# Sums of squares of the up and gate weights taken piece by piece as the pieces land, and the order of the middle stage rewritten

## The chip, the cores and the metric

The program runs on the 8 cores of one Trainium2 chip. Each core takes 512 tokens of one of four sequences (two cores to a sequence, the second of which recomputes what it needs of the first half), and no core sends anything to another. The metric is the device time of the slowest core, in microseconds (us). A core has five engines with instruction queues of their own: TensorE (PE, matmuls; its weight loads are shown as PEld), VectorE (DVE), ScalarE (ACT), GpSimd (POOL), and SyncE (SP), which here only issues transfers. Each engine takes its instructions strictly in the order in which they were written, and they meet through semaphores.

## The reference, cut to what matters

A layer norm feeds two branches, whose results are added to the input: a state-space branch (projection, a causal convolution with four taps, silu, a scan over time, a gate, a norm by groups, an output projection), and a mixture of experts with a shared expert.

```python
xn = _layernorm(x, axis=-1)
x = x + attn(xn) + ffn(xn)
# attn: zxbcdt = (xn @ W_in + b_in) * mup_vector
#       xBC = silu(conv(xBC) + conv_b); dt = softplus(dt + dt_bias); a = exp(dt * -exp(A_log))
#       states = associative_scan(a, dt * x * B); y = states . C + D_param * x
#       y = group_rmsnorm(y * silu(z)) * norm_w; y @ W_out + b_out
# ffn:  sh = (silu(g) * u) @ Ws_down, scaled by sigmoid; top 2 of 8 experts by the router's softmax
```

## The kernel before

All weights arrive as 32-bit floats and are turned on the chip into pairs of 16-bit floats, a high part and a low part, so that each product is made of three 16-bit matmuls (lines 611, 612, 613: high by high, high by low, low by high). Before a weight matrix is split it is scaled by a power of two, which comes from the largest column norm. The sum of squares behind that norm is made on PE: `gram` (line 661) multiplies each block of 128 columns by itself and adds all of them up in one PSUM bank; `norms` takes the diagonal on DVE, `spread` copies it to all rows with one matmul, `scale` reduces it on DVE, asks POOL for a power (`largest`) and gives the scale.

There are four matrices: WX (the input projection, 4 pieces), WGU (the up and gate weights, 4 pieces: the first and last land in the tile `xbc`, the second in `wd_h`, the third in `wd_l`), WDOWN and WZ.

The work falls into a front (loads, layer norm, first splits), a middle stage, a scan over 32 steps, and a tail (second half of the gates, output projection). In the middle stage every engine walks one list, `MAIN`, whose entries are pairs of a name and a number, and each engine picks out its own: 

- `feed p`: PE projects two blocks of 128 channels for the first half of the sequence, ACT copies both out of PSUM twice (lines 1062 and 1063); `conv p`: DVE runs three taps on each (line 1578, six instructions); `silu p`, `turn p` and `states p` carry them on over ACT and PE. `own`, `own conv`, `own silu` are the same for the core's own tokens. Feeds go from 0 to 8, own from 0 to 9.
- `tokens 1`: PE transposes the core's own normed tokens, ACT copies them out; `small` needs these copies.
- `experts n` (n from 0 to 16): PE computes a gate block, an up block (6 matmuls each) and spreads the router weights with one more (line 764); `inner n` multiplies the three on DVE (lines 1675 and 1681); `hidden high n` on ACT and `hidden low n` on POOL split the product; `down n` multiplies by the down weights on PE.
- `high (j, i)` is the high part of piece i by ACT, one instruction; `low (j, i)` its low part by DVE (line 1478). `split (j, i)` and `split low (j, i)` are the same piece done by ACT (two instructions, lines 1033 and 1035) and POOL (line 1287).
- `ends p` and `hidden low n` are POOL's; `after` makes POOL wait until DVE has come to some point.

The PSUM banks are two rings of three. `ring_a` serves projections that ACT reads, `ring_d` what DVE reads; the order of `MAIN` sets which item follows which in a bank, and PE waits for the reader of the item before. Between the marks `two banks` and `three banks` the second ring has two banks, as the third holds the carried state.

In the scan, `diff s` (lines 806 and 807), `carried` (850), `within` (865) and `c_times_b` (798) are PE's, `weigh` and `take_y` (1778) DVE's. The tables `Z_SPLIT_AT`, `Z_AT`, `OUT_NORM_AT`, `TOTAL_AT` and `GATES_AT` say at which of the 32 steps the gate weights are split, the first eight gate blocks are projected, the output weights are scaled, and so on.

## Time and profile before

| | us |
| --- | --- |
| median of 3 runs | 331.41 |
| range of the runs | 330.23 to 348.65 |
| the profiled execution, device time | 331.38 |
| its span on the slowest core (core 1) | 329.6 |
| spans of the eight cores | 324.5 to 329.6 |
| PE busy | 288.9 (88%) |
| DVE busy | 254.0 (77%) |
| ACT busy | 208.3 (63%) |
| POOL busy | 113.6 (34%) |

The span runs from the first to the last instruction of a core; the device time is 1.8 us longer. Times in the profile count from the span's start. Shares of busy time are means over stages that are bound by different engines, so the prediction reads them stretch by stretch.

### The profile page before, as it was taken

Reading aid. Unit: us, or ns where it says so; the run is one execution under the profiler, and the core shown is the slowest. Engines: PE = TensorE matmul, PEld = TensorE weight load, DVE = VectorE, ACT = ScalarE, POOL = GpSimd, SP = SyncE. Lnnn points to the kernel's source line nnn. Section 1 sums busy time; section 2 is a strip of 40 time slices with the busy share of each in tenths; the row PEclk is TensorE's granted clock in tenths of the full one; section 3 lists DMA queues with packets and bytes.
Section 4 is the critical chain, followed back from the end, with each engine's and each line's share of the span. In section 5 each row is a group of like instructions: output and inputs, shape, how many; then the busy total and the mean of one; then the engine's idle time right before and its main releaser. Section 6 shows DMA issues by size and latency. Waiting matters only on the chain. (4 is left out here: it accounts for less than half of the span.)

```text
span 329.6 us, 6343 instructions; the slowest of 8 cores (324.5 to 329.6 us)
## 1 busy us (share of the span) xinstructions
PE 288.9 (88%) x2423; PEld 184.3 (56%) x2423; DVE 254.0 (77%) x468; ACT 208.3 (63%) x388; POOL 113.6 (34%) x120
## 2 busy tenths in 40 slices
PE   0636968976999999999998799999969999899995
PEld 0613953552455554544443355898856786457884
DVE  3079688989996959999999953878998684975443
ACT  1269364858898876998595535657963778963000
POOL 2020030211713324137343125357893660532300
PEclk9969877999799999999999989999997999999999
DMA  7998600000000000010000058106510110000001
GB/s 192 309 333 273 250 0 2 0 1 2 0 2 1 3 0 2 3 64 0 2 0 1 0 96 288 34 4 131 191 33 11 26 34 0 2 0 1 2 0 64
DMA packets 8157, 19.41 MB, mean 59 GB/s; under 512 B 1024, under 2 KB 5728, under 8 KB 7232
## 3 DMA queue, kind: packets, MB, share of 16 engines
q1 hardware_dynamic: 8128, 19.01, 19.3%
q8 instruction: 19, 0.31, 0.4%
q14 instruction: 10, 0.08, 0.1%
HBM read 17.96 MB, written 1.05 MB: 58 GB/s over the span
## 5 line engine op out<-in xcount | busy, mean ns | idle before, releaser
L1578 DVE SCALAR_TENSOR_TENSOR arena<-arena,parm 128x512 f32<-128x512 f32 x45 | 35.5, 836 | 5.3 <-ACT arena L1063 4.4
L611 PE MATMUL bank<-xh,gu_h 128*128 128x512 f16 (+1 forms) x68 | 27.1, 398 | 8.2 <-DVE gu_l L1478 3.1
L1578 DVE SCALAR_TENSOR_TENSOR late<-arena,parm,late 128x512 f32<-128x512 f32 x42 | 29.2, 747 | 0.6 <-ACT late L1063 0.5
L1062 ACT ACTIVATE arena<-bank,ev_bias,ev_scale 128x512 f32<-128x512 f32 x29 | 22.7, 781 | 9.3 <-PE bank L613 5.4
L1004 PE MATMUL bank<-gu_l,xbc 128*128 128x256 f32 x128 | 28.2, 380 | 0.0
L612 PE MATMUL bank<-xl,gu_h 128*128 128x512 f16 (+1 forms) x68 | 27.0, 396 | 0.0
L613 PE MATMUL bank<-xh,gu_l 128*128 128x512 f16 (+1 forms) x68 | 26.8, 394 | 0.0
L1004 PEld LDWEIGHTS bank<-gu_l,xbc 128*128 128x128 f32 x128 | 24.2, 190 | 4.1 <-DVE wd_l L1809 0.8
L1778 DVE SCALAR_TENSOR_TENSOR xbc<-xbc,parm,bank 128x128 f32<-128x128 f32 x64 | 19.2, 343 | 8.7 <-PE bank L865 8.7
L1809 DVE SCALAR_TENSOR_TENSOR wd_l<-bank,gv,wd_l 128x256 f32<-128x256 f32 x32 | 14.0, 480 | 13.7 <-PE bank L1004 12.9
L661 PE MATMUL bank<-xbc 128*128 128x128 bf16 (+1 forms) x110 | 11.7, 274 | 13.5 <-DMA xbc<-w_x 10.8
L1328 POOL TENSOR_TENSOR late<-arena,late 128x512 f16<-128x512 f32 x8 | 11.8, 1474 | 34.0 <-DVE arena L1681 15.1
L1578 DVE SCALAR_TENSOR_TENSOR late<-late,parm 128x512 f32<-128x512 f32 x27 | 22.7, 840 | 0.0
L1337 POOL TENSOR_TENSOR arena<-sc,cf 128x1024 f32<-128x1024 f32 x8 | 15.5, 1948 | 17.0 <-DVE sc L1755 11.5
L611 PE MATMUL bank<-late,wx_h 128*128 128x512 f16 (+1 forms) x40 | 15.2, 388 | 6.8 <-DVE wx_l L1478 4.9
L1204 ACT ACTIVATE late<-bank,da 128x128 f32<-128x128 f32 x64 | 17.7, 408 | 4.6 <-PE bank L807 4.6
L1204 ACT ACTIVATE arena<-bank,da 128x128 f32<-128x128 f32 x64 | 17.8, 393 | 3.8 <-PE bank L807 3.8
L1328 POOL TENSOR_TENSOR arena<-arena 128x512 f16<-128x512 f32 (+1 forms) x9 | 11.8, 1311 | 23.2 <-ACT arena L1126 23.2
L661 PEld LDWEIGHTS bank<-xbc 128*128 128x128 bf16 (+1 forms) x110 | 9.7, 125 | 15.1 <-issue 10.2
L1063 ACT ACTIVATE late<-bank,late 128x512 f32<-128x512 f32 x23 | 18.0, 783 | 0.0
L806 PE MATMUL bank<-cb 128*128 128x128 bf16 x128 | 17.4, 223 | 0.6 <-ACT arena L1204 0.6
L807 PE MATMUL bank<-cumb,cb 96*128 96x128 bf16 x128 | 17.4, 223 | 0.0
(260 smaller groups left out, 801.2 us busy)
## 6 DMA issues: line engine op xcount, KB each, us to landing
xbc<-w_x SPq DMA_DIRECT2D x4, 640.0 KB, 10.2
xbc<-w_down SPq DMA_DIRECT2D x1, 2176.0 KB, 8.9
arena<-c_rows SPq DMA_DIRECT2D x32, 64.0 KB, 2.8
gu_h<-w_z SPq DMA_DIRECT2D x1, 2048.0 KB, 9.7
gu_l<-w_out SPq DMA_DIRECT2D x1, 2048.0 KB, 12.1
xbc<-w_gu SPq DMA_DIRECT2D x1, 1152.0 KB, 23.9
arena<-x SPq DMA_DIRECT2D x2, 512.0 KB, 8.7
xbc<-w_gu SPq DMA_DIRECT2D x1, 1024.0 KB, 15.5
```

The lines of the kernel that those rows point to most:

```text
L611: mm(o, wh, rh, start=start, stop=False)
L612: mm(o, wh, rl, start=False, stop=False)
L613: return mm(o, wl, rh, start=False, stop=stop)
L661: last = mm(b[0:m, 0:m], w, w, start=i == 0 and k == 0, stop=i == PIECES[j] - 1 and k + P >= width, skip_group_check=True)
L806: mm(b[:, span(h)], identb, maskneg, start=True, stop=False, skip_group_check=True)
L1004: last = mm(b[:, j * D:(j + 1) * D], xbc[:, n, span(2 * k + j)], wo[:, n, :], start=n == 2 * g, stop=n == 2 * g + 1)
L1062: fn(u[n % RU][:, TAPS - 1:UW], b[:, :], ACT.Identity, bias=ev_bias[:, j:j + 1], scale=ev_scale[:, j:j + 1])
L1063: ins = fn(acc[n % RACC], b[:, :], ACT.Identity, bias=tap_bias[:, k:k + 1], scale=tap_scale[:, k:k + 1])
L1204: ins = fn(lb[s % 4][:, span(h)], b[:, span(h)], ACT.Exp, bias=da_own[:, q, 4 * g + h:4 * g + h + 1])
L1328: gp.tensor_tensor(hl[f % DOWN_LAG][0:m, :], hin[f % 2][0:m, :], hh[f % DOWN_LAG][0:m, :], ALU.subtract).then_inc(s_hl.sem, 1)
L1578: ins = v.scalar_tensor_tensor(a, uu[:, j:j + TT], w, a, ALU.mult, ALU.add)
L1778: ins = v.scalar_tensor_tensor(xx, xx, d_par[:, n:n + 1], b[:, span(k)], ALU.mult, ALU.add)
```

## The change

The four transfers of WGU each get a semaphore of their own. A new helper, `gram_part`, waits for one piece and adds its blocks to the sum. The list has `gram part` 0, 1 and 2 right behind `feed 0`, then `feed 1`, then `gram`, which now is the last piece alone and signals DVE, and then `tokens 1`. Before, `feed 1` and `tokens 1` came first, and one wait for all four pieces stood ahead of all 66 matmuls.

The rest of `MAIN` is in a new order. What the prediction speaks of:

- `silu 0` moves from ahead of the first scale to behind `hidden high 0`; `experts 1` and `turn 0` come ahead of `feed 2`.
- `take tail` moves ahead of `conv 3`; `silu 2` moves behind `conv 3` and `turn 1`.
- The third piece of WDOWN goes from `high` and `low` (DVE) to `split` and `split low` (POOL).
- `two banks` now stands ahead of `experts 4` (before: ahead of `experts 5`), `three banks` ahead of `experts 12` (before: ahead of `experts 11`).
- `feed 7` moves ahead of `experts 7`; `low (WGU, 3)` moves from ahead of `conv 7` to behind it, and with it `low (WDOWN, 3)` now stands ahead of `conv 8`.
- `sums`, `take sums`, `cum` and `take cum` come earlier; `take cum` now is ahead of `own conv 9`.

In the scan, the first gate blocks are projected one step later (19 for 18), the first split of the gate weights comes one step earlier on ACT (8 for 9, and 9 for 11 on DVE), the output weights are scaled from step 19 (for 17), the two halves of the expert result are turned at steps 7 and 31 (for 5 and 29), and the gates' silu stands at step 30 (for 31, with nothing of ACT's between).

```diff
-Z_GRAM_AT, Z_SCALE_AT, Z_SPLIT_AT = 5, 7, (9, 11, 13, 14)
+Z_GRAM_AT, Z_SCALE_AT, Z_SPLIT_AT = 5, 7, (8, 12, 13, 14)
-OUT_NORM_AT = 17
-TOTAL_AT = {5: 0, 29: 1}
+OUT_NORM_AT = 19
+TOTAL_AT = {7: 0, 31: 1}
-Z_AT = {18: 0, 19: 1, 20: 2, 21: 3, 23: 4, 27: 5, 28: 6, 29: 7}
-GATES_AT = 31
+Z_AT = {19: 0, 20: 1, 21: 2, 22: 3, 23: 4, 27: 5, 28: 6, 29: 7}
+GATES_AT = 30
...
-    ("feed", 0), ("conv", 0), ("feed", 1), ("tokens", 1), ("silu", 0), ("gram", WGU), ("norms", WGU), ("spread", WGU),
+    ("ends", 0), ("conv", 0), ("feed", 0), ("gram part", 0), ("gram part", 1), ("gram part", 2), ("feed", 1),
+    ("gram", WGU), ("tokens", 1), ("norms", WGU), ("spread", WGU), ("conv", 1), ("scale", WGU), ("small", 0),
...
+        s_raw_gu = [sem(f"s_raw_gu{i}") for i in range(PIECES[WGU])]
...
+            gu_landing = []
             for raw_piece, piece in zip(raw_gu, gu_pieces(w_gu)):
-                sp.dma_start(raw_piece, piece).then_inc(s_raw[WGU], 16)
+                sp.dma_start(raw_piece, piece).then_inc(s_raw_gu[len(gu_landing)], 16)
+                gu_landing.append(piece)
...
+            def gram_part(i):
+
+                item = ("gram", WGU)
+                if i == 0 and d_before[item] is not None:
+                    pe.wait_ge(d_done.sem, d_done.at(d_before[item]))
+                pe.wait_ge(s_raw_gu[i], 16)
+                return gram(WGU, d_bank[d_bank_of[item]], [i])
...
+                if what == "gram part":
+                    gram_part(p)
                 if what == "gram":
-                    gram_of_all(p, s_raw[p], 16 * (PIECES[WGU] if p == WGU else 1))
+                    if p == WGU:
+                        gram_part(PIECES[WGU] - 1).then_inc(d_full.sem, 1)
+                    else:
+                        gram_of_all(p, s_raw[p], 16)
```

The lines of the changed file are numbered 4 higher for PE up to `gram`, 12 higher behind it, and 17 higher for ACT, POOL and DVE.

PE at the end of the front, before: the last matmul of `feed 1`, `tokens 1` (L637), the four pieces (L661), `spread` (L672), `small` (L648).

```order
L613 MATMUL bank<-late,wx_l 128x512
L637 MATMUL bank<-cf,arena 128x128 x8
L661 MATMUL bank<-xbc 128x128 x16
L661 MATMUL bank<-wd_h 128x128 x16
L661 MATMUL bank<-wd_l 128x128 x16
L661 MATMUL bank<-xbc 128x128 x18
L672 MATMUL bank<-late,one 128x128
L648 MATMUL bank<-wsm,arena 128x41 x16
```

The same place now, first where three pieces stand between `feed 0` and `feed 1`:

```order
L617 MATMUL bank<-late,wx_l 128x512
L665 MATMUL bank<-xbc 128x128 x16
L665 MATMUL bank<-wd_h 128x128 x16
L665 MATMUL bank<-wd_l 128x128 x16
L615 MATMUL bank<-late,wx_h 128x512
```

and then where the last piece (L665), `tokens 1` (L641), `spread` (L684) and `small` (L652) follow `feed 1`:

```order
L617 MATMUL bank<-late,wx_l 128x512
L665 MATMUL bank<-xbc 128x128 x18
L641 MATMUL bank<-cf,arena 128x128 x8
L684 MATMUL bank<-late,one 128x128
L652 MATMUL bank<-wsm,arena 128x41 x16
```

Three of four pieces have moved ahead of `feed 1`, and `tokens 1` behind the last.

DVE around the third piece of WDOWN, before: `inner 4` (L1675, L1681), `conv 4`, the low part (L1478), the first taps of `conv 5`.

```order
L1675 SCALAR_TENSOR_TENSOR arena<-bank,in_scale,arena 128x512
L1681 TENSOR_TENSOR arena<-arena,bank 128x512
L1578 SCALAR_TENSOR_TENSOR arena<-arena,parm 128x512 x6
L1478 SCALAR_TENSOR_TENSOR wd_l<-xbc,up_s,wd_h 128x1088
L1578 SCALAR_TENSOR_TENSOR arena<-arena,parm 128x512
```

The same place now: `inner 4`, `conv 4`, `inner 5`, the first tap of `conv 5`.

```order
L1692 SCALAR_TENSOR_TENSOR arena<-bank,in_scale,arena 128x512
L1698 TENSOR_TENSOR arena<-arena,bank 128x512
L1595 SCALAR_TENSOR_TENSOR arena<-arena,parm 128x512 x6
L1692 SCALAR_TENSOR_TENSOR arena<-bank,in_scale,arena 128x512
L1698 TENSOR_TENSOR arena<-arena,bank 128x512
L1595 SCALAR_TENSOR_TENSOR arena<-arena,parm 128x512
```

The low part has left DVE; POOL has one instruction of that size more.

DVE in the middle of the stage, before: `conv 6` in one row, `low (WGU, 3)` (L1478), `inner 7`, the six taps of `conv 7` in six rows, `conv 8` in one.

```order
L1578 SCALAR_TENSOR_TENSOR late<-arena,parm,late 128x512 x6
L1478 SCALAR_TENSOR_TENSOR gu_l<-xbc,up_s,gu_h 128x2304
L1675 SCALAR_TENSOR_TENSOR arena<-bank,in_scale,arena 128x512
L1681 TENSOR_TENSOR arena<-arena,bank 128x512
L1578 SCALAR_TENSOR_TENSOR late<-arena,parm,late 128x512
L1578 SCALAR_TENSOR_TENSOR late<-late,parm 128x512
L1578 SCALAR_TENSOR_TENSOR late<-arena,parm,late 128x512
L1578 SCALAR_TENSOR_TENSOR late<-late,parm 128x512
L1578 SCALAR_TENSOR_TENSOR late<-arena,parm,late 128x512
L1578 SCALAR_TENSOR_TENSOR late<-late,parm 128x512
L1578 SCALAR_TENSOR_TENSOR arena<-arena,parm 128x512 x6
```

The same place now: `conv 6` and the first tap of `conv 7` in one row, the other five taps, `inner 7`, both low parts (L1495), `inner 8`.

```order
L1595 SCALAR_TENSOR_TENSOR late<-arena,parm,late 128x512 x7
L1595 SCALAR_TENSOR_TENSOR late<-late,parm 128x512
L1595 SCALAR_TENSOR_TENSOR late<-arena,parm,late 128x512
L1595 SCALAR_TENSOR_TENSOR late<-late,parm 128x512
L1595 SCALAR_TENSOR_TENSOR late<-arena,parm,late 128x512
L1595 SCALAR_TENSOR_TENSOR late<-late,parm 128x512
L1692 SCALAR_TENSOR_TENSOR arena<-bank,in_scale,arena 128x512
L1698 TENSOR_TENSOR arena<-arena,bank 128x512
L1495 SCALAR_TENSOR_TENSOR gu_l<-xbc,up_s,gu_h 128x2304
L1495 SCALAR_TENSOR_TENSOR wd_l<-xbc,up_s,wd_h 128x1088
L1692 SCALAR_TENSOR_TENSOR arena<-bank,in_scale,arena 128x512
L1698 TENSOR_TENSOR arena<-arena,bank 128x512
```

`conv 7` now follows `conv 6` at once, and two low parts and two inners lie between `conv 7` and `conv 8`, where before there was nothing.

## Rows read from the trace of the kernel before

**Rows 1.** Page, head; part 5: group xcount | busy us, mean ns | idle before, releaser.

```profile
span 329.6 us, 6343 instructions; the slowest of 8 cores (324.5 to 329.6 us)
...
L1062 ACT ACTIVATE arena<-bank,ev_bias,ev_scale 128x512 f32<-128x512 f32 x29 | 22.7, 781 | 9.3 <-PE bank L613 5.4
```

**Rows 2.** Windows of core 1: stretch, length, busy us by engine, granted clock, DMA.

```profile
31.20:50.00 18.80, 13.60 (x137) 12.25 (x138) 14.67 (x35) 9.40 (x12) 3.25 (x5) 0.80 0.35 126
...
100.00:125.00 25.00, 24.70 (x256) 13.50 (x255) 17.31 (x23) 20.87 (x34) 8.42 (x12) 1.00 0.01 2
125.00:150.00 25.00, 24.41 (x177) 11.64 (x176) 23.97 (x35) 22.03 (x36) 7.37 (x12) 1.00 0.06 22
```

**Rows 3.** Transfer issues: what, queue, count, KB, us from issue to landing.

```profile
xbc<-w_down SPq DMA_DIRECT2D x1, 2176.0 KB, 8.9
...
xbc<-w_gu SPq DMA_DIRECT2D x1, 1152.0 KB, 23.9
...
wd_l<-w_gu SPq DMA_DIRECT2D x1, 1024.0 KB, 20.5
```

**Rows 4.** Timeline, front: start us, us, engine, line, operation, [idle before <-releaser].

```profile
8.32 0.62 SPq L561 DMA_DIRECT2D wd_l<-w_gu  x1
...
26.62 0.38 PE L611 MATMUL bank<-late,wx_h 128*128 128x512 f16 x1
...
28.99 0.38 PE L613 MATMUL bank<-late,wx_l 128*128 128x512 f16 x1
...
31.20 4.07 DVE L1578 SCALAR_TENSOR_TENSOR arena<-arena,parm 128x512 f32<-128x512 f32 x6
31.38 0.35 SPq L567 DMA_DIRECT2D xbc<-w_down  x1
...
32.97 1.89 PE L661 MATMUL bank<-xbc 128*128 128x128 bf16 x16 [2.65 <-DMA xbc<-w_gu]
...
37.02 1.19 PE L661 MATMUL bank<-xbc 128*128 128x128 bf16 x18
38.25 0.29 DVE L1454 TENSOR_TENSOR late<-bank,cf 128x128 f32<-128x128 f32 x1 [2.98 <-PE bank L661]
...
38.92 3.66 PE L648 MATMUL bank<-wsm,arena 128*128 128x41 f32 x32
```

**Rows 5.** Timeline, PE alone, its waits in the middle stage.

```profile
49.69 0.58 PE L611 MATMUL bank<-xh,gu_h 128*128 128x512 f16 x1 [3.05 <-DVE gu_l L1478]
...
73.93 0.39 PE L611 MATMUL bank<-late,wx_h 128*128 128x512 f16 x1 [1.84 <-ACT out_t L1088]
82.55 0.39 PE L611 MATMUL bank<-xh,gu_h 128*128 128x512 f16 x1 [2.83 <-DVE carrier L1616]
...
175.56 0.39 PE L611 MATMUL bank<-xh,gu_h 128*128 128x512 f16 x1 [1.57 <-DVE arena L1675]
188.98 1.77 PE L817 MATMUL bank<-cf,xbc 128*128 128x128 f32 x8 [2.23 <-DVE cumb L1493]
```

**Rows 6.** Timeline, DVE alone, middle stage.

```profile
90.53 4.96 DVE L1578 SCALAR_TENSOR_TENSOR arena<-arena,parm 128x512 f32<-128x512 f32 x6
95.41 1.34 DVE L1478 SCALAR_TENSOR_TENSOR wd_l<-xbc,up_s,wd_h 128x1088 f16<-128x1088 f32 x1
...
124.03 4.97 DVE L1578 SCALAR_TENSOR_TENSOR arena<-arena,parm 128x512 f32<-128x512 f32 x6 [4.45 <-ACT arena L1063]
```

**Rows 7.** Timeline, POOL alone, middle stage.

```profile
85.48 4.47 POOL L1287 TENSOR_TENSOR wd_l<-xbc,wd_h 128x1088 f16<-128x1088 f32 x2
...
90.71 1.58 POOL L1328 TENSOR_TENSOR late<-arena,late 128x512 f16<-128x512 f32 x1 [0.51 <-ACT late L1126]
```

**Rows 8.** Timeline, ACT alone, middle stage.

```profile
83.81 1.19 ACT L1033 ACTIVATE xbc<-xbc,up_s 128x1088 f32<-128x1088 f32 x1
```

**Rows 9.** Waits of PE, scan and tail: who, line <- releaser: us, times, longest.

```profile
PE bank L611 <- DVE late L1478: 2.3, 1, 2.3
PE bank L850 <- DVE xbc L1778: 0.9, 1, 0.9
```

66 lines of the change are left out of this document (33 added, 33 removed).

## The prediction

> **What bounds the kernel now.** The page's head gives 329.6 us for the slowest core [rows 1], and its busy shares (PE 88%, DVE 77%) are means over stages, so the next view is the windows. In the front (31 to 50 us) PE is busy for 13.6 of 18.8 us and DVE for 14.7 [rows 2]: both wait for each other. From 100 to 125 us PE is busy for 24.7 of 25 us and DVE for only 17.3, and then from 125 to 150 both are full (24.4 and 24.0) [rows 2]. So in the middle stage PE and DVE take turns as the bound, and a microsecond saved on one engine counts only as far as the other one keeps up.
>
> Third, the waits of PE tell what it stands for. Ahead of the first sum of squares it waits 2.65 us for the last piece of the up and gate weights [rows 4]; then 3.05 us for the first low part, 1.84 for ACT's copies of a turned block, 2.83 for DVE's reading of the tail, 1.57 at experts 14, and 2.23 us at 188.98, where the x tokens wait for DVE to read the cumulative sums [rows 5]. After that the scan is PE's: two waits, of 2.3 and 0.9 us, lead its list there [rows 9].
>
> **The front.** The third piece is issued at 8.32 and lands 20.5 us later, at 28.8; PE's matmuls on the last one start at 32.97 [rows 3, 4]. The two pieces ahead of these are issued earlier on the same queue; I take them as landed by then too. Feed 1 now starts at 26.62, right when feed 0 is done, and its last matmul at 28.99, so its 12 matmuls follow each other by 0.22 us and take about 2.6 us [rows 4]. In the new order the three parts start at 26.6. At the pace of the last piece (18 matmuls in 1.19 us) two parts take 2.2 us, to 28.8; the third ends at about 29.9, feed 1 at 32.5, the last piece runs from 33.0 to 34.2 instead of from 37.02 to 38.2, and tokens 1 to 35.3.
>
> What DVE can do with that is less than 4 us. Its conv 0 runs from 31.20 to 35.27, as before, so the norms start at 35.3 instead of 38.25: **3.0 us earlier** [rows 4]. Behind feed 1 and tokens 1, both now late, two things are queued. Conv 1 needs feed 1's copies from ACT, the last at 32.5 plus two copies of 0.78 us [rows 1], 34.1, and it is wanted at 35.6: hidden. The small products need four copies of the tokens and take 3.66 us [rows 4]. With 0.78 us a copy, which is more than these shorter copies should need, they end at 35.3 + 3.1 + 3.7 = 42.1; DVE wants them at about 41.7, right behind the scale. I take them as just hidden; at worst 0.4 us of the gain goes. The down weights land at 31.38 + 8.9 = 40.3 [rows 3, 4], ahead of their own sums, which follow the small products. So the first expert starts at 46.7 instead of 49.69. Term: **-3.0 us**. If the third piece came 3 us later than here, feed 1's copies would be late for conv 1 and the term would shrink to 1 or 2.
>
> **The two waits of 1.84 and 2.83 us.** Both go: ACT's turn 1 no longer stands behind silu 2, which waits for conv 2, and the tail is read ahead of conv 3 instead of behind it. But little of this reaches the end. DVE runs without a pause from the router's arithmetic to conv 5 in both orders, and PE's next goal, down 0, needs DVE's weighted B. So I take **0** at this point beyond the 3 us that DVE already has; what the shorter waits are worth is that PE is not late afterwards. The bound below is 4.67 us, if PE alone set the pace.
>
> **The third down piece.** DVE loses one instruction of 1.34 us [rows 6]. POOL gets one of 2.2 us (two took 4.47) [rows 7], in a stretch where it has long waits, and ACT one more of 1.19 us [rows 8]. On DVE the loss is -1.3 us. Against it stands that a tap of DVE beside a POOL instruction is slower: conv 4 took 4.96 us beside a POOL split of 1.58, where conv 0 took 4.07 with POOL idle [rows 4, 6, 7]. So 0.9 us comes back, and the term is **-0.4 us**; its bounds are -1.3 (POOL runs beside instructions that read PSUM) and +0.9 (the whole 2.2 us blocks DVE).
>
> The Trainium skill says in "SBUF — State Buffer", section on the shared port pair's contention, that DVE and GpSimd hold that pair exclusively: a DVE instruction with two SBUF inputs, such as these taps, waits until the GpSimd instruction has ended. By that rule the upper bound, +0.9 us, would hold each time, and the sum below would be 325.7 instead of 324.4. The 0.9 us above agrees with the rule in kind.
>
> **DVE's idle stretch.** Of its 7.7 idle us from 100 to 125, 4.45 lie ahead of conv 8, whose blocks PE projects late [rows 2, 6]. In the new order DVE has there a low part of the up and gate weights (2304 columns, by the 1.34 us of the 1088 columns some 2.8 us) and one of 1.34 us, so about 4 us of work fill the gap. The same low part is missing ahead of conv 7, so that DVE wants conv 7's blocks 2.8 us earlier; PE in turn projects them ahead of experts 7 instead of behind, 13 matmuls of 0.22 us, 2.8 us earlier. ACT, 21 of 25 us busy there [rows 2], carries 1.19 us more. Of the 4 us I take **-2.5**, with bounds of 0 (the wait only moves ahead of conv 7) and -5 (most of the 7.7 goes).
>
> For PE to deliver this, it must lose 2.9 us of waits between 50 and 187 us behind the front, out of 1.84, 2.83 and 1.57 [rows 5]; that is there.
>
> **The end of the stage.** The cumulative sums are read ahead of own conv 9, and the bank of the first x tokens no longer waits for them; the 2.23 us wait [rows 5] turns into one for own conv 9 itself. PE gets four transposes (half of 1.77 us) done in it, DVE does its 0.6 us of reading earlier: **-0.3 us**, bounds 0 and -2.2.
>
> **The scan.** The first gate block waits 2.3 us for its low parts [rows 9]; one step later, a `diff` (0.5 us) runs in that time: -0.4. The expert result's second half leaves the bank ring at step 29, and so the wait of 0.9 us for the bank of step 30 loses half its cause: -0.4. The rest of the tables moves work between engines with slack: 0. Term: **-0.8 us**, bounds 0 and -3.
>
> **Sum.** -3.0 - 0.4 - 2.5 - 0.3 - 0.8 = -7.0 us. The profiled execution took 331.38 us in all (a span of 329.6 and 1.8 around it), which is the median of the runs shown, 331.41. So **324.4 us**.
>
> **Rivals.**
> - *Only the front arrives* (328.0): the new order trades waits one for one, because ACT, not PE or DVE, feeds conv 7 and conv 8 and now carries a longer split right ahead of that stretch. For it: ACT is 21 of 25 us busy from 100 to 125 [rows 2]. Against it: the waits of 1.84 and 2.83 us have a plain cause in the old order, and it is gone. 331.4 - 3.0 - 0.4 = 328.0; from 326.5 to 330.
> - *All waits go* (321.5): DVE's idle loses 5, the end 1.1 us more, the scan as above: 324.4 - 2.5 - 0.4 = 321.5. Against it: orders seldom leave two full engines without any wait.
> - *Slower, by the two banks*: from `experts 4` to `experts 11` the second ring has two banks, one block earlier at its start and one later at its end than before. With two banks PE's up block waits for the inner before last on DVE. If own conv and the taps stand ahead of that inner, PE waits as it did at experts 14, 1.57 us [rows 5], at each of experts 8 to 12: 5 x 1.57 = 7.9 us, which turns 324.4 into 332.3. It decides from some 1.4 us a block. Against it: experts 5 to 10 already run on two banks, and PE stands for only 0.3 + 0.6 = 0.9 us from 100 to 150 with that [rows 2].
> - *The change does not do what it says*: if the first three pieces landed with the last, PE would stand ahead of feed 1 until 33.0, feed 1 would end at 39 and the norms gain nothing; the landing at 28.8 speaks against it [rows 3, 4]. I give it no chance of its own.
>
> **How the numbers follow.** The forecast (322.5 to 326.5) gets 0.50, only the front 0.31, all waits gone (below 322.5) 0.11, the two banks (above 330) 0.08. The range that leaves out no more than 0.2 is 320.5 to 330. A change of over 2%, about what a measurement of this kernel can tell from none, means below 324.8: all of the third case and a little over two thirds of the forecast's own, 0.11 + 0.35 = 0.46. Above 338 I see 0.03, the far end of the two banks. The rest, 0.51, is within 2%.
>
> **What would show it.** In the new profile: the last piece's 18 matmuls at 33 us with three groups of 16 ahead of feed 1; the norms on DVE at 35.3; the first expert at 46.7; no wait of PE near 74 and 82 us of over 1 us; conv 8 on DVE, which begins at 124.03 [rows 6], at about 120 though two low parts and an inner now stand ahead of it; the four x transposes at about 183; the scan's end 7 us earlier. Wrong would be: norms later than 36.5 (the front), a wait of over 3 us ahead of conv 7 (the idle stretch), PE waits of over 1 us at experts 8 to 12 (the two banks), taps of over 1.5 us at the new POOL split (the third piece).

## The result, and the profile after

The changed kernel takes 329.58 us (median of 13 runs) where the kernel before takes 331.41; the ratio is 0.9946, with a 95% interval of 0.993 to 0.9962. That is 1.8 us, where 7.0 were forecast. The profiled execution's slowest core is now core 4 with a span of 327.4 us (before: core 1, 329.6), and the eight cores lie closer together, 325.5 to 327.4 us for 324.5 to 329.6. Ratios leave out the runs in which one die ran at a lower clock (two of these 13, at 364 us), and medians are of all runs.

The windows of core 4 after, by the columns of [rows 2]:

```profile
31.20:50.00 18.80, 16.41 (x111) 13.47 (x110) 15.37 (x37) 8.74 (x12) 3.04 (x5) 0.73 0.41 133
36.20:44.40 8.20, 7.51 (x38) 7.32 (x39) 5.16 (x14) 3.16 (x5) 3.04 (x5) 0.57 0.55 186
70.00:100.00 30.00, 22.36 (x134) 10.89 (x134) 27.70 (x36) 23.68 (x32) 11.54 (x10) 0.94 0.00 1
100.00:125.00 25.00, 24.69 (x255) 13.62 (x254) 20.18 (x25) 23.08 (x39) 7.25 (x9) 1.00 0.01 2
125.00:150.00 25.00, 25.00 (x203) 12.48 (x205) 22.63 (x34) 22.32 (x37) 7.70 (x16) 1.00 0.06 23
240.00:250.00 10.00, 8.37 (x102) 6.53 (x100) 9.61 (x16) 7.53 (x24) 9.84 (x7) 1.00 0.17 27
```

And the same view of core 1 before, in three stretches that [rows 2] do not have:

```profile
36.20:44.40 8.20, 7.82 (x88) 7.18 (x84) 5.29 (x14) 0.06 (x1) 1.22 (x2) 0.89 0.29 105
...
70.00:100.00 30.00, 24.81 (x174) 11.74 (x173) 29.57 (x42) 25.20 (x36) 9.73 (x9) 0.94 0.00 1
...
240.00:250.00 10.00, 7.36 (x68) 5.29 (x69) 10.00 (x16) 5.66 (x19) 9.84 (x7) 0.87 0.10 23
```

Three things stand in them. In the front (36.2 to 44.4) PE's granted clock has fallen from 0.89 to 0.57: it is busy nearly as long as before, but for 38 matmuls instead of 88 (36 of those now run ahead of this stretch). DVE's idle time has moved: 0.43 + 7.69 = 8.1 us from 70 to 125 before, 2.30 + 4.82 = 7.1 us after. And in the scan (240 to 250) the granted clock is 1.00, where it was 0.87.

The timeline of PE alone on core 4 after, in the front:

```profile
27.71 1.08 PE L665 MATMUL bank<-xbc 128*128 128x128 bf16 x16
28.64 1.08 PE L665 MATMUL bank<-wd_h 128*128 128x128 bf16 x16
29.55 1.08 PE L665 MATMUL bank<-wd_l 128*128 128x128 bf16 x16
...
33.06 1.20 PE L665 MATMUL bank<-xbc 128*128 128x128 bf16 x18
34.09 1.04 PE L641 MATMUL bank<-cf,arena 128*128 128x128 f32 x8
36.12 0.49 PE L684 MATMUL bank<-late,one 128*128 128x128 f32 x2 [0.98 <-DVE late L1471]
37.29 6.99 PE L652 MATMUL bank<-wsm,arena 128*128 128x41 f32 x32 [0.69 <-ACT arena L1065]
...
49.09 0.38 PE L615 MATMUL bank<-xh,gu_h 128*128 128x512 f16 x1 [0.73 <-DVE gu_l L1495]
```

DVE alone on the same core: conv 0, the norms, and the first instruction that reads the small products.

```profile
31.80 4.06 DVE L1595 SCALAR_TENSOR_TENSOR arena<-arena,parm 128x512 f32<-128x512 f32 x6
35.78 0.28 DVE L1471 TENSOR_TENSOR late<-bank,cf 128x128 f32<-128x128 f32 x1
...
44.38 0.19 DVE L1534 TENSOR_REDUCE lmax<-bank 128x4 f32<-128x32 f32 x1 [2.17 <-PE bank L652]
```

The three pieces are done by 30.6, the last starts at 33.06, and the norms stand at 35.78 for 38.25 in [rows 4]. Then the gain is spent: the small products wait 0.69 us for ACT's copies of the tokens and take 6.99 us instead of 3.66, and DVE waits 2.17 us for them. The first expert begins at 49.09 for 49.69 in [rows 5].

PE alone in the middle stage, its longest waits, answering to [rows 5]:

```profile
83.50 0.39 PE L776 MATMUL bank<-cmbb,cb 96*128 96x512 bf16 x1 [2.77 <-DVE arena L1692]
...
91.51 0.38 PE L615 MATMUL bank<-arena,wd_h 128*128 128x512 f16 x1 [3.15 <-issue]
...
190.42 0.63 PE L829 MATMUL bank<-cf,xbc 128*128 128x128 f32 x4 [2.82 <-DVE arena L1692]
```

DVE alone in the middle stage, answering to [rows 6]: the end weights, the weighted B, conv 6 to conv 8, own conv 0.

```profile
84.15 2.35 DVE L1638 TENSOR_TENSOR w_end<-w_end,dt 128x128 f32<-128x128 f32 x1
86.53 4.88 DVE L1644 TENSOR_TENSOR arena<-bank,w_end 128x512 f32<-128x512 f32 x8
...
106.96 4.58 DVE L1595 SCALAR_TENSOR_TENSOR late<-arena,parm,late 128x512 f32<-128x512 f32 x6
114.84 0.75 DVE L1595 SCALAR_TENSOR_TENSOR late<-arena,parm,late 128x512 f32<-128x512 f32 x1 [3.30 <-ACT late L1080]
...
126.02 0.75 DVE L1692 SCALAR_TENSOR_TENSOR arena<-bank,in_scale,arena 128x512 f32<-128x512 f32 x1 [1.88 <-ACT arena L1164]
...
127.48 4.06 DVE L1595 SCALAR_TENSOR_TENSOR arena<-arena,parm 128x512 f32<-128x512 f32 x6
132.69 0.75 DVE L1595 SCALAR_TENSOR_TENSOR arena<-arena,parm 128x512 f32<-128x512 f32 x1 [1.14 <-ACT late L1080]
```

POOL alone, answering to [rows 7]: the first two low parts of the down weights, and the third, which is new here.

```profile
84.09 4.56 POOL L1304 TENSOR_TENSOR wd_l<-xbc,wd_h 128x1088 f16<-128x1088 f32 x2 [3.92 <-ACT wd_h L1052]
...
105.42 2.26 POOL L1304 TENSOR_TENSOR wd_l<-xbc,wd_h 128x1088 f16<-128x1088 f32 x1
```

The wait of 4.45 us ahead of conv 8 is gone, but three stand in its place: 3.30 ahead of conv 7, 1.88 ahead of inner 8, 1.14 ahead of own conv 0. Conv 8 begins at 127.48, not at 120. PE has two long waits again, now from 80 to 92 us (before from 72 to 83) and for others: inner 3, and the weighted B (the second is given as "issue", but ends with DVE's row at 86.53). The weighted B is late because `w_end` (DVE's end weights) took 2.35 us beside POOL's first low part. Before, on core 1, it took 0.28:

```profile
83.97 0.28 DVE L1621 TENSOR_TENSOR w_end<-w_end,dt 128x128 f32<-128x128 f32 x1
```

The Trainium skill has a rule for such a pair, in "SBUF — State Buffer", section "Who interferes with whom": a DVE instruction with two SBUF inputs and a GpSimd instruction that reads SBUF exclude each other, and the one that issues second is blocked until the first has ended. The rows agree: half of POOL's 4.56 us from 84.09 ends at 86.37, and `w_end`, which began behind it at 84.15, ends at 86.50.

PE's waits in the scan after (who, line <- releaser: us, times, longest), answering to [rows 9]:

```profile
PE bank L615 <- DVE late L1495: 1.1, 1, 1.1
...
PE bank L862 <- DVE xbc L1795: 0.4, 1, 0.4
```

To see how far this holds beyond one core, I cut each core's span at three instructions of PE's timeline: the starts of feed 0's first matmul, of the first expert's first matmul, and of the last matmul of experts 16's up block. That gives a front, a middle, and a scan with tail. Half clock means that the granted clock fell to the lower level, 1.2 GHz.

| over eight cores | front: mean (max) | middle: mean | scan and tail: mean | half clock near 246 us |
| --- | --- | --- | --- | --- |
| before | 25.3 (27.4) | 143.6 | 135.2 | 8 cores |
| after | 25.7 (25.9) | 145.7 | 132.1 | none |

So the mean core lost 0.4 us in the front and 2.0 in the middle, and won 3.1 in the scan. These come to 0.7 us; the slowest core, which the metric takes, won 2.2, because the spread between the cores shrank. Which parts of the change do this is what the experiments ask.

### The profile page after: what moved, and what is told of

Read it like the earlier page. It is cut to its first block, busy times and chain, and to the rows that moved or that the text cites. A ratio compares the mean times of both kernels' runs of the same rounds, so it can differ in the third digit from the quotient of the medians.

```text
span 327.4 us, 6344 instructions; the slowest of 8 cores (325.5 to 327.4 us)
## 1 busy us (share of the span) xinstructions
PE 289.2 (88%) x2423; PEld 186.5 (57%) x2423; DVE 252.4 (77%) x467; ACT 205.8 (63%) x387; POOL 120.0 (37%) x121
## 3 DMA queue, kind: packets, MB, share of 16 engines
HBM read 17.96 MB, written 1.05 MB: 58 GB/s over the span
## 4 chain that ended last, share of the span: by engine, by line
PE 53%; DVE 27%; ACT 7%; issue 7%; DMA 3%; POOL 1%; SPq 0%; DVEq 0%; ACTq 0%; POOLq 0%
DVE late L1595 11%; PE bank L1021 9%; PE bank L615 6%; PE bank L616 6%; PE bank L617 6%; PE bank L877 4%; DVE arena L1595 4%; DMA xbc<-w_x 3%; PE bank L862 3%; DVE arena L1692 2%; PE bank L652 2%; PE bank L665 2%; PE bank L810 2%; DVE gu_l L1495 2%; PE bank L829 2%
## 5 line engine op out<-in xcount | busy, mean ns | idle before, releaser
L1595 DVE SCALAR_TENSOR_TENSOR late<-arena,parm,late 128x512 f32<-128x512 f32 x42 | 32.3, 817 | 3.3 <-ACT late L1080 3.3
L1595 DVE SCALAR_TENSOR_TENSOR arena<-arena,parm 128x512 f32<-128x512 f32 x45 | 33.3, 786 | 1.1 <-ACT late L1080 1.1
L616 PE MATMUL bank<-xl,gu_h 128*128 128x512 f16 (+1 forms) x68 | 27.1, 399 | 0.0
L1021 PEld LDWEIGHTS bank<-gu_l,xbc 128*128 128x128 f32 x128 | 24.2, 190 | 4.1 <-DVE wd_l L1826 0.8
L1345 POOL TENSOR_TENSOR late<-arena,late 128x512 f16<-128x512 f32 x8 | 14.5, 1810 | 30.1 <-ACT late L1143 30.1
L665 PE MATMUL bank<-xbc 128*128 128x128 bf16 (+1 forms) x110 | 11.1, 268 | 11.3 <-DMA xbc<-w_x 11.3
L1692 DVE SCALAR_TENSOR_TENSOR arena<-bank,in_scale,arena 128x512 f32<-128x512 f32 (+1 forms) x17 | 12.6, 743 | 7.3 <-PE bank L617 3.2
L1164 ACT ACTIVATE arena<-bank,down_s 128x512 f32<-128x512 f32 (+1 forms) x17 | 11.8, 692 | 9.2 <-PE bank L617 9.2
```

Of the source, the lines that this page charges most:

```text
L616: mm(o, wh, rl, start=False, stop=False)
L665: last = mm(b[0:m, 0:m], w, w, start=i == 0 and k == 0, stop=i == PIECES[j] - 1 and k + P >= width, skip_group_check=True)
L1021: last = mm(b[:, j * D:(j + 1) * D], xbc[:, n, span(2 * k + j)], wo[:, n, :], start=n == 2 * g, stop=n == 2 * g + 1)
L1345: gp.tensor_tensor(hl[f % DOWN_LAG][0:m, :], hin[f % 2][0:m, :], hh[f % DOWN_LAG][0:m, :], ALU.subtract).then_inc(s_hl.sem, 1)
L1595: ins = v.scalar_tensor_tensor(a, uu[:, j:j + TT], w, a, ALU.mult, ALU.add)
L1692: v.scalar_tensor_tensor(h, b[0:m, :], in_scale[0:m, 0:1], gact[n % 2][0:m, :], ALU.mult, ALU.mult).then_inc(d_done.sem, 1)
```

## The experiments

The table collects all of them, in the measures above; "last gap" is the time on DVE from inner 15 to inner 16, which is 4.2 us where TensorE keeps its clock there and 5.5 to 5.9 where it falls. Ratios are to the kernel before on the same chips. Letters say which parts are as after: F the front's order, M the middle's, S the scan's tables.

| kernel | parts | us | ratio (95%) | front: mean (max) | middle | scan | half clock in the last gap |
| --- | --- | --- | --- | --- | --- | --- | --- |
| after | FMS | 329.58 | 0.9946 (0.993 to 0.9962) | 25.7 (25.9) | 145.7 | 132.1 | 8 cores |
| e1 scan only | S | 327.86 | 0.989 (0.9861 to 0.9919) | 25.4 (27.0) | 143.8 | 132.1 | 4 |
| e2 no scan | FM | 331.89 | 1.0008 (0.9987 to 1.0028) | 24.7 (25.9) | 144.9 | 134.5 | 8 |
| e3 pieces behind tokens | MS | 327.96 | 0.9883 (0.9857 to 0.9909) | 24.2 (24.7) | 145.3 | 132.1 | 8 |
| e4 front only | F | 330.52 | 0.9959 (0.994 to 0.9978) | 25.1 (25.9) | 143.7 | 135.0 | 2 |
| e5 gate blocks only | part of S | 329.22 | 0.9958 (0.9939 to 0.9977) | 24.8 (27.0) | 143.6 | 133.3 | 4 |
| e6 other tables | part of S | 328.15 | 0.9919 (0.9889 to 0.995) | 25.0 (27.4) | 143.6 | 132.6 | 4 |
| e7 tokens ahead | MS, own front | 327.03 | 0.9903 (0.9869 to 0.9937) | 24.3 (24.9) | 145.4 | 132.2 | 8 |
| e8 two pieces ahead | S, own front | 325.47 | 0.9848 (0.9821 to 0.9875) | 24.1 (24.2) | 143.6 | 132.2 | 3 |
| e9 banks later | e7 + edit | 327.40 | 0.9888 (0.9861 to 0.9914) | 24.4 (24.9) | 144.8 | 132.0 | 8 |
| e10 third piece on DVE | e7 + edit | 326.53 | 0.9873 (0.9854 to 0.9892) | 24.4 (24.9) | 144.6 | 132.2 | 8 |
| e11 sums later | e7 + edit | 326.61 | 0.9876 (0.9853 to 0.9898) | 24.3 (24.9) | 144.6 | 132.0 | 8 |
| e12 idle stretch alone | e8 + edit | 325.50 | 0.9837 (0.9817 to 0.9856) | 24.0 (24.2) | 143.4 | 132.3 | 3 |
| e13 POOL behind | e7 + edit | 327.12 | 0.9882 (0.9863 to 0.9902) | 24.5 (24.9) | 144.2 | 132.2 | 8 |
| e14 pieces behind tokens | S, own front | 325.73 | 0.9846 (0.9824 to 0.9869) | 24.0 (24.0) | 143.8 | 132.2 | 6 |

### The scan's tables alone, and all but them

The first edit puts the five tables of the scan, the first part of the change's diff, into the kernel before and nothing else; the second takes them out of the changed kernel.

> The kernel before with the five tables of the scan as they are after, and nothing else of the change. Theory A (the measured gain is the scan's): over the eight cores the front and the middle of the changed kernel gain nothing, since its first expert starts at 48.5 us on the mean over the cores against 48.3 before; and every core of before shows a stretch of half the granted clock in the scan (242 to 250 us) that no core of after has. Then this kernel takes 329.3 to 329.9 us, the whole gain or more of it (1.8 us), and its trace has no stretch of half clock between 200 and 300 us. Theory B (the scan's tables are worth the 0.8 us of the prediction, and the rest comes from the front and the middle): 330.6 us or more, and the stretch of half clock stays.

> The changed kernel with the five tables of the scan as they were before. Theory A: 331 to 332.5 us, no gain against the kernel before, and a stretch of half the granted clock near 245 us on the cores. Theory B: 330.4 us or less.

The scan's tables alone give 327.86 us, 1.1% less than before, and twice the gain of the whole change. All the rest together gives 1.0008, nothing. The windows of the first one's core 5 from 240 to 250, to be read beside the 0.87 above:

```profile
240.00:250.00 10.00, 8.72 (x155) 6.85 (x156) 9.79 (x17) 6.29 (x20) 8.92 (x6) 1.00 0.10 23
```

The scan goes from 135.2 to 132.1 us: 1.2 us from the first gate block's wait (2.3 to 1.1 on the slowest cores), 0.5 from the bank's (0.9 to 0.4), and what is left, 1.4 us, is put down to the half clock, under which the first gate blocks ran on every core of before and on none here. The second kernel shows the price of the clock apart from that of the wait: six of its cores wait 2.0 us alike; the four of them that keep the clock take 133.5 us for the scan, the two that fall 135.1.

### Which of the tables

> The kernel before with one table of the scan changed: the first four gate blocks one step later (19 to 22 for 18 to 21). Theory Z (the scan's gain hangs on the first gate block's wait): with one step more, the wait of 2.3 us for the low part of the gate weights falls to about 1.1 us, TensorE keeps its full clock behind it, and most of the scan's 3.1 us (135.2 to 132.1 us from the last expert to the end, mean over the cores) comes: 328 to 329.2 us. Rival R (the prediction's sizes, 0.4 us for this table; the rest comes from the earlier split of the gate weights and the other tables): 330.6 us or more, with the stretch of half clock near 246 us still there.

> The kernel before with the other four tables of the scan as after, and the gate blocks at their old steps. Theory Z: the wait at the first gate block stays above 2 us, the half clock near 246 us stays, and only the wait of 0.9 us for a bank shortens: 330.7 to 331.5 us. Rival R: 329.3 us or less.

Waits of PE in the scan, first with the gate blocks one step later and nothing else:

```profile
PE bank L611 <- DVE late L1478: 1.5, 1, 1.5
PE bank L850 <- DVE xbc L1778: 0.9, 1, 0.9
```

and with the other four tables and not this one:

```profile
PE bank L611 <- DVE late L1478: 1.5, 1, 1.5
...
PE bank L850 <- DVE xbc L1778: 0.4, 1, 0.4
```

Neither theory holds in both runs. The first comes out nearly as theory Z says (329.22 for 328 to 329.2 us, though the wait is 1.5 us and not 1.1), the second as rival R says (328.15). Each half alone shortens the wait, from 2.0 to 2.3 us over the cores of before to 1.5 here, the second because DVE ends the last low part 0.4 us earlier. Of its four tables the earlier first split is the likely reason for that; it was not tried alone. One core of eight still fell to the half clock in the first kernel and none in the second. So both halves reach most of the gain by one mechanism, and they don't add: the scan takes 133.3 and 132.6 us.

### The front, put together in other ways

In the third kernel the changed one's four pieces stand behind tokens 1:

```diff
-    ("ends", 0), ("conv", 0), ("feed", 0), ("gram part", 0), ("gram part", 1), ("gram part", 2), ("feed", 1),
-    ("gram", WGU), ("tokens", 1), ("norms", WGU), ("spread", WGU), ("conv", 1), ("scale", WGU), ("small", 0),
+    ("ends", 0), ("conv", 0), ("feed", 0), ("feed", 1), ("tokens", 1), ("gram part", 0), ("gram part", 1),
+    ("gram part", 2), ("gram", WGU), ("norms", WGU), ("spread", WGU), ("conv", 1), ("scale", WGU), ("small", 0),
```

The fourth is the kernel before with the change's front (the semaphores and `gram_part` of the change, too):

```diff
-    ("feed", 0), ("conv", 0), ("feed", 1), ("tokens", 1), ("silu", 0), ("gram", WGU), ("norms", WGU), ("spread", WGU),
+    ("feed", 0), ("conv", 0), ("gram part", 0), ("gram part", 1), ("gram part", 2), ("feed", 1),
+    ("gram", WGU), ("tokens", 1), ("silu", 0), ("norms", WGU), ("spread", WGU),
```

The seventh moves tokens 1 in the changed kernel ahead of the last piece:

```diff
-    ("gram", WGU), ("tokens", 1), ("norms", WGU), ("spread", WGU), ("conv", 1), ("scale", WGU), ("small", 0),
+    ("tokens", 1), ("gram", WGU), ("norms", WGU), ("spread", WGU), ("conv", 1), ("scale", WGU), ("small", 0),
```

> The changed kernel with its front's order on TensorE as before: feed 0, feed 1, tokens 1, then the four pieces of the sum of squares one behind the other; the order of the middle stage and the scan's tables stay as after. Theory A1 (the pieces do not pay: the small products behind them take 5 to 7 us instead of 3.66, at a granted clock of 0.54 to 0.69 instead of 0.75 to 0.91 in the stretch from 36 to 44 us): 328.5 to 330 us, the same as after or faster; the small products take 3.66 us again, and the first expert starts within 0.5 us of after's 48.5 (mean over the cores). Theory B1 (the pieces do pay on a core whose last piece lands late, as on the slowest core of before, 49.69 us): 330.5 to 332 us.

> The kernel before with only the front's new order on TensorE (feed 0, three pieces, feed 1, the last piece, tokens 1); the middle stage and the scan's tables as before. Theory A1 (the pieces do not pay): 331 to 332 us, no gain; small products of 5 to 7 us, and the first expert on the mean over the cores between 48 and 49 us. Theory B1 (the front's 3 us arrive and the new middle order loses them): 328 to 329.5 us.

> The changed kernel with tokens 1 put ahead of the last piece of the sum of squares, behind feed 1, so that ACT's four copies of the tokens begin 1.1 us earlier. The norms should not move (DVE's conv 0 ends last there). Theory T (the small products are slow because their inputs come late and TensorE pauses 0.98 and 0.69 us ahead of them): they begin near 36.4 us, take about 3.7 us, and the first expert comes 24.1 us behind feed 0 on nearly all cores (after: 25.9 on seven of eight): 327.8 to 328.6 us. Theory C (the clock falls at 37 to 39 us in any case once the three pieces stand ahead of feed 1): the small products still take over 5 us, the first expert stays at 25 to 26 us behind feed 0, and the time is 329 to 329.8 us.

With the pieces behind tokens 1 the new middle and scan take 327.96 us, 1.6 us less than with the change's front; the intervals do not overlap. With tokens 1 only moved ahead of the last piece they take 327.03 us, on another chip; the ratio, 0.9903, lies between the two, and its interval just touches that of after. So the order that the change gives to the front costs time in this kernel. In the old middle it gains a little (330.52 us, 0.9959), between what theories A1 and B1 expected. How it depends on the core is seen in the front's length: in e7 it is 24.1 us on six cores, and 24.9 on the two whose small products still ran mostly at the half clock. In after it is 25.9 on seven of eight. One of those two is core 7, here on PE:

```profile
34.02 1.19 PE L665 MATMUL bank<-xbc 128*128 128x128 bf16 x18
...
36.82 5.71 PE L652 MATMUL bank<-wsm,arena 128*128 128x41 f32 x32 [0.73 <-ACT arena L1065]
```

Theory T is closer than theory C, though not whole: early tokens save six cores. Nor does the change's own order always cost so much: with the same front, after has seven cores of 25.1 us and more, e4 five and e2 three.

What the front can give at all is seen in the kernel before on other cores than the slowest. This is PE on its core 5:

```profile
31.83 1.08 PE L661 MATMUL bank<-xbc 128*128 128x128 bf16 x16
...
34.59 1.19 PE L661 MATMUL bank<-xbc 128*128 128x128 bf16 x18
```

There the last piece had landed when PE came to it: the row shows no wait where [rows 4] show 2.65 us, the sum is done at 35.8, and DVE goes from conv 0 to the norms without a pause, with nothing to gain. Over the eight cores of before this wait is 2.65, 2.05, 1.25, 1.16, 1.05, 0.77, 0.17 and 0 us. On the two cores with over 2 us TensorE also fell to the half clock, and the 66 matmuls took over 5 us instead of 3.9; these two have fronts of 27.1 and 27.4 us, and the slowest core is one of them.

### A front without its cost, on the old middle

Both kernels have the scan's tables as after and the middle as before. Against the kernel before, the first has besides the tables two pieces ahead of feed 1 and the other two behind tokens 1:

```diff
-    ("feed", 0), ("conv", 0), ("feed", 1), ("tokens", 1), ("silu", 0), ("gram", WGU), ("norms", WGU), ("spread", WGU),
+    ("feed", 0), ("conv", 0), ("gram part", 0), ("gram part", 1), ("feed", 1), ("tokens", 1), ("silu", 0),
+    ("gram part", 2), ("gram", WGU), ("norms", WGU), ("spread", WGU),
```

and the second, against the first, all four behind tokens 1, each with its own wait:

```diff
-    ("feed", 0), ("conv", 0), ("gram part", 0), ("gram part", 1), ("feed", 1), ("tokens", 1), ("silu", 0),
-    ("gram part", 2), ("gram", WGU), ("norms", WGU), ("spread", WGU),
+    ("feed", 0), ("conv", 0), ("feed", 1), ("tokens", 1), ("silu", 0),
+    ("gram part", 0), ("gram part", 1), ("gram part", 2), ("gram", WGU), ("norms", WGU), ("spread", WGU),
```

> The scan's tables as after, the middle stage as before, and a front of its own: feed 0, two pieces, feed 1, tokens 1, then the third and the last piece. Of the scan's tables alone (327.86 us) the first expert came 26.7 to 27.0 us behind feed 0 on the two cores whose last piece landed late, and 24.0 to 25.8 on the others. Theory T: all cores come to 24.0 to 24.5 us, as the last piece then has only itself and the third behind its landing, and the tokens' copies are early: 325.5 to 327 us, faster than the scan's tables alone. Theory C: the small products fall under the half clock as after, the first expert comes at 25 to 26 us behind feed 0 on most cores, and the time is 327.5 to 328.5 us.

> The best kernel (325.5 us; two pieces ahead of feed 1) with all four pieces behind tokens 1, each with its own wait; middle stage as before, scan's tables as after. What differs from the scan's tables alone (327.9 us) is only that TensorE begins on the first three pieces while the last is still under way. Theory S (the waits for single pieces are what pays, and the place of the pieces is not): the first expert comes 24.0 to 24.5 us behind feed 0 on all cores, time 325 to 326 us. Rival (pieces have to stand ahead of feed 1 to be done when the last one lands): first expert at 25 to 26 us behind feed 0 on the cores where it lands late, time 326.5 to 328 us.

325.47 and 325.73 us, ratios 0.9848 and 0.9846: both faster than after by more than their intervals. Below the scan's tables alone (0.989) they lie by 0.4% or 1.4 us; the medians differ by 2.1 to 2.4 us, but come from different chips, and the intervals overlap from 0.9861 on. The fronts say it more clearly: 27.0 us at most for the scan's tables alone, 24.2 and 24.0 here. PE on the slowest core of the second (core 3):

```profile
31.62 1.08 PE L665 MATMUL bank<-xbc 128*128 128x128 bf16 x16
...
34.38 1.19 PE L665 MATMUL bank<-xbc 128*128 128x128 bf16 x18
36.89 0.49 PE L684 MATMUL bank<-late,one 128*128 128x128 f32 x2 [1.32 <-DVE late L1471]
37.21 3.66 PE L652 MATMUL bank<-wsm,arena 128*128 128x41 f32 x32
...
47.99 0.38 PE L615 MATMUL bank<-xh,gu_h 128*128 128x512 f16 x1 [0.36 <-DVE gu_l L1495]
```

The small products take 3.66 to 3.71 us on all eight cores of this kernel, and the front is 24.0 us on all eight. In this execution, though, the last piece landed at most 1.3 us after PE had come to the first, and on core 3 only 0.15; on the two late cores of before it was 2.0 and 2.6. A landing as late as those is in e3, which has the pieces in the same place, on its core 3:

```profile
30.27 1.08 PE L665 MATMUL bank<-xbc 128*128 128x128 bf16 x16
...
33.42 1.21 PE L665 MATMUL bank<-xbc 128*128 128x128 bf16 x18 [0.23 <-DMA xbc<-w_gu]
```

The last piece lands 3.1 us after PE came to the first, PE waits 0.23 us for it, and the front is 24.1 us. So the pieces need not stand ahead of feed 1: what pays is that PE begins on the first three while the last is under way. One wait for all four held 66 matmuls back for the last 18.

### Parts of the middle

The idle stretch alone, on e8's kernel:

```diff
-    ("experts", 7), ("down", 3), ("hidden low", 4), ("hidden low", 5), ("after", ("conv", 6)),
-    ("after", ("inner", 6)), ("ends", 6), ("low", (WGU, 3)), ("ends", 7), ("hidden low", 6), ("ends", 8),
-    ("inner", 7), ("feed", 7), ("states", 4), ("turn", 5), ("conv", 7), ("hidden high", 6), ("turn", 6),
+    ("feed", 7), ("experts", 7), ("down", 3), ("hidden low", 4), ("hidden low", 5), ("after", ("conv", 6)),
+    ("after", ("inner", 6)), ("ends", 6), ("ends", 7), ("hidden low", 6), ("ends", 8),
+    ("conv", 7), ("inner", 7), ("low", (WGU, 3)), ("low", (WDOWN, 3)), ("states", 4), ("turn", 5), ("hidden high", 6), ("turn", 6),
...
-    ("experts", 8), ("inner", 8), ("low", (WDOWN, 3)), ("turn", 7), ("silu", 8), ("hidden low", 7), ("own", 0),
+    ("experts", 8), ("inner", 8), ("turn", 7), ("silu", 8), ("hidden low", 7), ("own", 0),
```

> The best kernel so far (two pieces ahead of feed 1, middle stage as before, scan's tables as after: 325.5 us, middle 143.6 us) with one part of the new middle alone: feed 7 ahead of experts 7, and both low parts (up and gate, down) between inner 7 and conv 8, so that they lie in DVE's wait of 4.4 us. The prediction's term says 2.5 us faster: middle 141.1 us, time 323 us. Theory W (TensorE is full there, 24.7 of 25 us, and DVE's wait only moves ahead of conv 7): middle 143 to 144 us, time 325 to 326 us, with a wait of over 2.5 us ahead of conv 7.

325.50 us for 325.47, and a middle of 143.4 for 143.6: nothing. DVE on its core 1:

```profile
111.06 0.75 DVE L1595 SCALAR_TENSOR_TENSOR late<-arena,parm,late 128x512 f32<-128x512 f32 x1 [3.44 <-ACT late L1080]
...
129.92 0.75 DVE L1595 SCALAR_TENSOR_TENSOR arena<-arena,parm 128x512 f32<-128x512 f32 x1 [2.09 <-ACT late L1080]
```

The low parts do fill the old wait, and the waits reappear ahead of conv 7 (3.44 us) and own conv 0 (2.09). PE, which makes the blocks for both, is busy for 24.2 of the 25 us from 100 to 125 in this kernel too; ACT, which copies them out, for 19.8.

The other four edits go into e7's kernel, one each. The two banks begun behind experts 4 again:

```diff
-    ("experts", 3), ("two banks", 0), ("experts", 4), ("tail decay", 0), ("split", (WDOWN, 0)),
+    ("experts", 3), ("experts", 4), ("tail decay", 0), ("split", (WDOWN, 0)),
...
-    ("feed", 5), ("split", (WDOWN, 2)), ("hidden high", 3), ("turn", 2), ("conv", 4), ("down", 0), ("states", 1),
+    ("feed", 5), ("split", (WDOWN, 2)), ("hidden high", 3), ("turn", 2), ("conv", 4), ("down", 0), ("two banks", 0), ("states", 1),
```

> The changed kernel with tokens 1 ahead of the last piece (the run before, 327.0 us, whose middle stage takes 145.4 us from the first expert to the last, mean over the cores, against 143.6 with the old order), and the second ring's two banks begun behind experts 4 again. Theory W (waits pass on): the wait of 2.8 us at the router's spread of experts 4 goes, TensorE waits that much longer for the weighted B ahead of down 0, as DVE sets the pace there; middle 145 to 145.6 us, time 326.5 to 327.5 us. Theory B (the earlier two banks are what the new order pays with): middle 143.5 to 144.3 us, time 325.3 to 326.3 us.

The third down piece back on ACT and DVE:

```diff
-    ("after", ("conv", 4)), ("split low", (WDOWN, 2)), ("weigh b", 0), ("inner", 4), ("split", (WDOWN, 1)),
-    ("feed", 5), ("split", (WDOWN, 2)), ("hidden high", 3), ("turn", 2), ("conv", 4), ("down", 0), ("states", 1),
+    ("after", ("conv", 4)), ("weigh b", 0), ("inner", 4), ("split", (WDOWN, 1)),
+    ("feed", 5), ("high", (WDOWN, 2)), ("hidden high", 3), ("turn", 2), ("conv", 4), ("down", 0), ("states", 1),
...
-    ("conv", 5), ("down", 1), ("experts", 6), ("states", 2), ("turn", 3), ("down", 2), ("inner", 6), ("conv", 6),
+    ("low", (WDOWN, 2)), ("conv", 5), ("down", 1), ("experts", 6), ("states", 2), ("turn", 3), ("down", 2), ("inner", 6), ("conv", 6),
```

> The same kernel (tokens 1 ahead of the last piece) with the third piece of the down weights given back to ACT's high and DVE's low, ahead of conv 5. The prediction's term says 0.4 us slower (bounds 0.9 faster to 1.3 slower): middle 145.8 us, time 327.4 us. Theory W (DVE waits 1.4 to 1.8 us for inner 5 and over 3 us for conv 7 behind it, so that the low part fits into the waits): no change, middle 145.2 to 145.6 us.

The cumulative sums back behind own conv 9:

```diff
-    ("inner", 13), ("own conv", 8), ("hidden low", 12), ("own silu", 7), ("own", 9), ("cum", 0), ("take cum", 0),
-    ("hidden high", 13), ("experts", 14), ("inner", 14), ("down", 10), ("down", 11), ("own conv", 9), ("down", 12),
+    ("inner", 13), ("own conv", 8), ("hidden low", 12), ("own silu", 7), ("own", 9),
+    ("hidden high", 13), ("experts", 14), ("inner", 14), ("down", 10), ("down", 11), ("own conv", 9), ("cum", 0), ("take cum", 0), ("down", 12),
```

> The same kernel (tokens 1 ahead of the last piece) with the cumulative sums and their reading behind own conv 9 again. Theory E (the end of the stage costs: the x tokens' second bank waits 2.8 us for inner 15 instead of 2.2 us for the cumulative sums, and TensorE runs the last expert at half the granted clock on every core, so that inner 16 comes 5.9 us behind inner 15 instead of 4.7): the gap falls to 4.7 to 5 us, middle 144.2 to 144.6 us, time 326 us. Rival P (the end is late because own conv 9 takes 4.8 to 5 us beside a POOL instruction, not because of the banks): middle stays at 145.2 us or more, time 327 us.

POOL's hidden low 13 held until own conv 9 is done:

```diff
-    ("hidden high", 14), ("own silu", 8), ("experts", 15), ("own silu", 9), ("inner", 15), ("hidden low", 13),
+    ("hidden high", 14), ("own silu", 8), ("experts", 15), ("own silu", 9), ("inner", 15), ("after", ("own conv", 9)), ("hidden low", 13),
```

> The changed kernel with tokens 1 ahead of the last piece (327.0 us, middle 145.4 us), and POOL's hidden low 13 held back until own conv 9 is done. From inner 9 to inner 15 the new order takes 48.9 us on DVE on every core, the old one 48.4, and inner 16 comes 5.9 us behind inner 15 instead of 4.0 to 4.9. Theory P (POOL's instruction beside own conv 9 makes DVE late by 0.9 us; TensorE then waits 2.8 us at the x tokens and falls to half the granted clock on every core): own conv 9 takes 4.06 us instead of 4.96, inner 9 to inner 15 takes 48.0 us, TensorE's wait at the x tokens falls to 1.9 us, some cores keep the full clock near 190 us, middle 143.5 to 144.5 us, time 325.3 to 326.3 us. Rival (the order of TensorE's own work at the end sets it): DVE is 0.9 us earlier, but the half clock stays on all cores and the middle falls by no more than 0.5 us; time 326.6 to 327.2 us.

All four lie at 326.5 to 327.4 us beside e7's 327.03 (ratios of 0.9873 to 0.9888 for 0.9903), and their intervals overlap with its own. Their middles, 144.2 to 144.8 us, are below its 145.4, but kernels with the same middle differ by that much too (144.9 in e2, 145.7 in after), so nothing below 0.8 us is told apart here. What the traces tell is this. PE's wait of 2.8 us at experts 4 stays with the banks begun later:

```profile
PE bank L776 <- DVE arena L1692: 2.8, 1, 2.8
```

so my reading of that wait in the expectation was wrong, and the two banks are not its cause. With the sums later, PE waits 2.5 us for them instead of 2.8 for inner 15, the last gap stays at 5.8 to 5.9 us, and the half clock stays on every core: theory E falls. With hidden low 13 held back, DVE on core 4 reads:

```profile
182.04 4.06 DVE L1595 SCALAR_TENSOR_TENSOR late<-arena,parm,late 128x512 f32<-128x512 f32 x6
187.46 0.75 DVE L1692 SCALAR_TENSOR_TENSOR arena<-bank,in_scale,arena 128x512 f32<-128x512 f32 x1 [1.36 <-POOL arena L1345]
```

Own conv 9 takes 4.06 us again instead of 4.96, and inner 15 waits 1.36 us for that same POOL instruction, which holds the buffer that it writes. From inner 9 to inner 15 DVE takes 48.5 us for 48.9, not 48.0, and TensorE still falls on all cores. Theory P was right about conv 9 and wrong about what it brings: PE's wait at the x tokens falls from 2.8 to 2.4 us, not to 1.9.

## Why the prediction was wrong, point by point

Two terms make up most of the miss: the front's -3.0, of which the first expert on the slowest core shows 0.6, and the idle stretch's -2.5, which is 0. The middle then lost 2.0 us that no term held, and the scan won more than its term. That 329.58 still lies within 320.5 to 330 is luck: without the scan's tables, a small term of the sum, it is 331.89 (e2).

**The front, -3.0.** The landing, the three pieces, the last piece at 33 and the norms (35.78 for 35.3, on a core whose feed 0 starts 0.6 us later than in [rows 4]) came as forecast. The step that failed is the next one, "I take them as just hidden; at worst 0.4 us of the gain goes". The small products were priced at the 3.66 us of [rows 4], in a place where PE had always come out of a long run of matmuls. Behind tokens 1, with two pauses of 0.98 and 0.69 us ahead, they ran at the lower clock level and took 6.99 us (5.0 to 7.0 over the cores), and DVE waited 2.17. A second error lies in the base: the 2.65 us were read on the slowest core, and six of the eight cores of before had 0 to 1.25. With the tokens early the front does give something: 1.4 us by the ratios of e8 and e14 against e1, 2.1 to 2.4 by the medians, 2.8 and 3.0 by the longest front.

**The two waits, 0.** They did not "both go". The 1.84 went; in place of the 2.83 stand 2.77 and 3.15 us, and PE idles 7.6 us from 70 to 100, where it idled 5.2. The prediction asked PE to lose 2.9 us of waits and it gained some.

**The third down piece, -0.4.** Conv 6 beside POOL's split took 4.58 us for 4.06, so 0.5 came back where 0.9 was allowed. But giving the piece back to DVE made nothing slower (326.53 for 327.03 us, with overlapping intervals), since DVE waits 3.30 us for conv 7 anyway. The term is not shown; if anything its sign is the other one.

**DVE's idle stretch, -2.5.** Wrong, and settled by e12: 0. The lower bound, "the wait only moves ahead of conv 7", was the case. The rows that decide it were in the prediction's own evidence, with PE at 24.7 of 25 us [rows 2].

**The end of the stage, -0.3.** The wait moved from the sums to inner 15 and grew to 2.8 us. The last gap was 4.2 us on four cores of before and 5.6 to 5.8 on the other four; after it is 5.9 on all eight, at the half clock. In every kernel with the new middle (after, e2, e3, e7, e9, e10, e11, e13) all eight cores fall there; in those with the old one two to six do. On DVE, inner 9 to inner 15 takes 48.9 us for 48.4. Together this is most of the middle's loss. What goes with the fall is the wait ahead of it: in the eight kernels with the old end of the stage PE waits 2.2 us there on every core, and 30 of 64 cores fall; in the eight with the new one it waits 2.3 to 2.8, and 64 of 64 do. Whether the length of the wait alone decides is not shown. Neither the sums' place nor POOL's instruction beside own conv 9 makes the wait long by itself (2.5 us in e11, 2.4 in e13); which part of the new order does, stays open.

**The scan, -0.8.** Right in place and sign, and mis-sized by a factor of four: 3.1 us (e1). The wait lost 1.2 us instead of 0.4, since the other tables (e6) shorten it as well as the later block (e5). And the sum held nothing for the clock, which on all cores of before fell behind that wait and costs 1.6 us when it does (e2).

**The rivals.** "Only the front arrives" names a time, 328.0 with a span of 326.5 to 330, in which the result lies, but not what happened: the front did not arrive, and the scan did. The waits were traded one for one, as it says. Of the signs of error one came true, the wait of over 3 us ahead of conv 7. The two banks did nothing: from 92 to 187 us PE has no wait of over 0.3 us on core 4. "All waits go" was also added up wrongly: with its own 2.5 us for DVE's idle time and 1.1 for the end it names 320.8, not 321.5.
